# Dispatch by halves of the slots with sums kept in PSUM, and the attention's first q and k loaded in the projections

## The edit

The first quad's q and k have buffers that outlive the projections. The projections' jobs have 1024 tokens instead of 2048, and after the job that follows the first half of them the four heads' 16 loads and four rows of constants are issued on the same queue. In the attention, each later load of one head is issued behind a placing.

The dispatch takes the first 1024 slots for all 32 tiles, then the second. Eight blocks of 128 slots by 256 fill four PSUM banks, in which the products sum over all tiles; ScalarE copies them out once per half. The products follow the logits by three units. The maxima are cut on GpSimd and turned eight tiles at a time, in a PSUM slot of the logits, and copied by ScalarE. The loop is written out in full.

```diff
+def load_head(sp, qt, kt, r, head, parts_q, parts_k, loaded):
+
+    rows = slice(head * HD, (head + 1) * HD)
+    sp.dma_start(qt[r:r + HD, :], parts_q[0, rows, :]).then_inc(loaded, 16)
+    sp.dma_start(kt[r:r + 2 * HD, :], parts_k[:, rows, :]).then_inc(loaded, 16)
+    sp.dma_start(qt[r + HD:r + 3 * HD, :], parts_q[:, rows, :]).then_inc(loaded, 16)
+    sp.dma_start(kt[r + 2 * HD:r + 3 * HD, :], parts_k[0, rows, :]).then_inc(loaded, 16)
...
-    HALF = N // 2
+    HALF = N // 4
...
+                if j == len(jobs) // 2:
+                    sp.wait_ge(minus_set, 1)
+                    for s in stored:
+                        sp.wait_ge(s, 32 * (len(jobs) // 4))
+                    for h in range(4):
+                        load_head(sp, first_q[h // 2], first_k[h // 2], 64 * (h % 2), h, parts_q, parts_k, first_loaded)
+                        sp.dma_start(first_k[h // 2][64 * (h % 2) + ROWS:64 * (h % 2) + ROWS + 3, :], minus[:, :]
+                                     ).then_inc(first_loaded, 16)
             for s in stored:
                 sp.wait_ge(s, 32 * len(jobs) // 2)
+            sp.wait_ge(first_loaded, 16 * 5 * 4)
...
-            load(0)
             sp.wait_ge(set_up, 1)
-            for i in range(2):
-                for j in range(2):
-                    for r in (ROWS, 64 + ROWS):
-                        sp.dma_start(k[i][j][r:r + 3, :], minus[:, :]).then_inc(minus_placed, 16)
-            load(1)
-            placed = 0
-            for quad in range(2, QUADS):
+            for j in range(2):
+                for r in (ROWS, 64 + ROWS):
+                    sp.dma_start(k[1][j][r:r + 3, :], minus[:, :]).then_inc(minus_placed, 16)
+            waiting = [(quad, h) for quad in range(1, QUADS) for h in range(4)]
+            for u in range(NU):
+                place(u)
+                if not waiting:
+                    continue
+                quad, h = waiting[0]
                 over = FIRST_STEP[G * (quad - 1)]
-                while placed < NU and ITEM_STEP["M", placed] < over:
-                    place(placed)
-                    placed += 1
-                sp.wait_ge(st_ready, 4 * over)
-                load(quad)
-            for u in range(placed, NU):
-                place(u)
+                if (u >= 2 if quad == 1 else ITEM_STEP["M", u] >= over):
+                    if h == 0 and quad >= 2:
+                        sp.wait_ge(st_ready, 4 * over)
+                    load(quad, h)
+                    waiting.pop(0)
...
+    HALF_EB = EB // 2
+    UNITS_D = 2 * T
+    LAG, EX, DISP = 3, 4, 3
+    CHUNK = 8
+    CUT_AFTER = {T + CHUNK * j + CHUNK - 1: j for j in range(T // CHUNK)}
+    TURN_AFTER = {min(n + 3, UNITS_D - 1 + LAG): j for n, j in CUT_AFTER.items()}
+    SLOT_ORDER = [what for n in range(UNITS_D + LAG)
+                  for what in [("L", n)] * (n < UNITS_D) + [("T", j) for at, j in TURN_AFTER.items() if at == n]]
+    SLOT_AT = {what: i for i, what in enumerate(SLOT_ORDER)}
...
+        @block.tensor
+        def _(pe):
+            def wait_slot(what):
+                i = SLOT_AT[what] - 2
+                if i < 0:
+                    return
+                before, n = SLOT_ORDER[i]
+                pe.wait_ge(sub_done if before == "L" else c_kept, n + 1)
+
+            def logits(n):
+                half, t = half_of(n)
+                wait_slot(("L", n))
+                for b in range(UNIT // BANK):
+                    at, e0 = slot(("L", n)) + b * BANK, half * UNIT + b * BANK
+                    for i, (xp, pp, c) in enumerate(TERMS):
+                        pe.matmul(ps[:, at:at + BANK], xlnT[:, xp, c, t * P:(t + 1) * P], phi[:, pp, c, e0:e0 + BANK],
+                                  start=(i == 0), stop=False)
+                    mm = pe.matmul(ps[:, at:at + BANK], m.onesb[0:3, :], pb3[0:3, e0:e0 + BANK], start=False, stop=True)
+                mm.then_inc(l_ready, 1)
+
+            def products(n):
+                half, t = half_of(n)
+                pe.wait_ge(d_ready, n + 1)
+                for eb in range(HALF_EB):
+                    if t == 0 and half and eb % 2 == 0:
+                        pe.wait_ge(xa_kept, eb // 2 + 1)
+                    at = (XACC + eb // 2) * BANK + (eb % 2) * D
+                    for i, (dp, xp) in enumerate(((0, 0), (0, 1), (1, 0))):
+                        mm = pe.matmul(ps[:, at:at + D], disp[:, n % DISP, dp, eb * P:(eb + 1) * P], xtok[:, t, xp, :],
+                                       start=(t == 0 and i == 0 and eb % 2 == 0), stop=(t == T - 1 and i == 2 and eb % 2 == 1))
+                mm.then_inc(xa_ready, 1)
+
+            def turn(j):
+                wait_slot(("T", j))
+                pe.wait_ge(c_cut, j + 1)
+                at = slot(("T", j))
+                for t in range(CHUNK):
+                    mm = pe.transpose(ps[0:3 * PS, at + t * P // 2:at + (t + 1) * P // 2].bitcast(BF16),
+                                      m3[j % 2][:, t, :, :].rearrange("p a s -> p (a s)"), m.identb[:, :])
+                mm.then_inc(c_turned, 1)
+
+            for n in range(UNITS_D + LAG):
+                if n < UNITS_D:
+                    logits(n)
+                if n >= LAG:
+                    products(n - LAG)
+                if n in TURN_AFTER:
+                    turn(TURN_AFTER[n])
...
+                    wait(act, xa_ready, v - DISP + 1)
+                    act.wait_ge(d_made, v + 1)
+                    act.copy(disp[:, v % DISP, 0, :], ex[:, v % EX, :]).then_inc(high, 1)
+                if n - LAG in (T - 1, UNITS_D - 1):
+                    half = (n - LAG) // T
+                    act.wait_ge(xa_ready, n - LAG + 1)
+                    for b in range(HALF_EB // 2):
+                        act.activation(xacc[:, HALF_EB * half + 2 * b:HALF_EB * half + 2 * b + 2, :].rearrange("p e d -> p (e d)"),
+                                       ps[:, (XACC + b) * BANK:(XACC + b + 1) * BANK], ACT.Copy,
+                                       scale=1.0 / (D_SCALE * XLN_SCALE)).then_inc(xa_kept, 1)
+                if n in TURN_AFTER:
+                    j = TURN_AFTER[n]
+                    act.wait_ge(c_turned, j + 1)
+                    act.copy(mct[0:3 * PS, j * CHUNK * P:(j + 1) * CHUNK * P],
+                             ps[0:3 * PS, slot(("T", j)):slot(("T", j)) + BANK].bitcast(BF16)).then_inc(c_kept, 1)
...
+            def cut_maxima(j):
+
+                parts = m3[j % 2]
+                pool.wait_ge(mc_made, j + 1)
+                wait(pool, c_turned, j - 1)
+                pool.tensor_copy(parts[:, :, 0, :], mc[:, :, :]).then_inc(c_chain, 1)
+                pool.wait_ge(c_chain, 3 * j + 1)
+                pool.tensor_tensor(mrest[:, :, :], mc[:, :, :], parts[:, :, 0, :], ALU.subtract).then_inc(c_chain, 1)
+                pool.wait_ge(c_chain, 3 * j + 2)
+                pool.tensor_copy(parts[:, :, 1, :], mrest[:, :, :]).then_inc(c_chain, 1)
+                pool.wait_ge(c_chain, 3 * j + 3)
+                pool.tensor_tensor(parts[:, :, 2, :], mrest[:, :, :], parts[:, :, 1, :], ALU.subtract).then_inc(c_cut, 1)
...
-                        dve.scalar_tensor_tensor(xacc[:, eb:eb + 2, :],
-                                                 ps[:, (XACC + pair) * BANK:(XACC + pair + 1) * BANK].rearrange("p (e d) -> p e d", e=2),
-                                                 1.0 / (D_SCALE * XLN_SCALE), xacc[:, eb:eb + 2, :],
-                                                 ALU.mult, ALU.add).then_inc(xa_read, 1)
...
+                if n in CUT_AFTER:
+                    j = CUT_AFTER[n]
+                    tiles = slice(j * CHUNK, (j + 1) * CHUNK)
+                    dve.wait_ge(md_done, 2 * n + 2)
+                    wait(dve, c_cut, j)
+                    dve.tensor_tensor(mc[:, :, :], mcp[:, 0, tiles, :], mcp[:, 1, tiles, :], ALU.max).then_inc(mc_made, 1)
+                if n > 0:
+                    sums(n - 1)
+            sums(UNITS_D - 1)
```

More of the change, by code:

```diff
@@ L397, in project_qkv @@
         cut = sb("cut", [P, 2, 2, HALF], F16)
+        minus = sb("minus", [3, N], F16)
         w_loaded = [sem(f"w_loaded{i}") for i in range(3)]
@@ L403, in project_qkv @@
         v_made, v_kept = sem("v_made"), sem("v_kept")
+        minus_set, first_loaded = sem("minus_set"), sem("first_loaded")
         block = ctx.enter_context(nc.Block())
-        jobs = [(i, oc, hf) for oc in range(DC) for i in range(2) for hf in range(2)]
+        jobs = [(i, oc, hf) for oc in range(DC) for i in range(2) for hf in range(N // HALF)]
         @block.sync
@@ L460, in _ @@
         def _(pool):
+            pool.memset(minus[:, :], -1.0 / M_SCALE).then_inc(minus_set, 1)
             pool.memset(v[:, :, :, HD:VW], 1.0)
@@ L577, with attention @@
 PLACED = 8
-def attention(nc, m, ps, tag, layer, v, attn, parts_q, parts_k, denom_bias):
+def attention(nc, m, ps, tag, layer, v, attn, parts_q, parts_k, denom_bias, first_q, first_k):
     with phase_of(nc, tag) as (ctx, sem, sb):
```

(102 more changed lines are left out.)

48 lines of the change are left out of this document (3 added, 45 removed).

## What the kernel has to compute

```python
x = x + attn_a(layernorm(x))
x = x + ffn(layernorm(x))
x = x + attn_b(layernorm(x))
x = x + ffn(layernorm(x))

def ffn(x):
    logits = (einsum('tzd,ed->tze', x, phi_w) + phi_b).reshape(t, z, n, p)   # n = 64, p = 32
    D = softmax(logits, axis=3)
    C = softmax(logits, axis=2)
    X_tilde = einsum('tznp,tzd->npd', D, x)
    ...
    Y_tilde = einsum('npd,ndH->npH', X_tilde, expert_w) + expert_b[:, None, :]
    return einsum('tznp,npH->tzH', C, Y_tilde)
```

## Baseline

| | us |
|---|---|
| median of 3 runs | 5369.27 (5364.77 to 5371.13) |
| the profiled execution: time / span | 5370.71 / 5369.0 |
| PE / DVE / ACT / POOL busy | 4616.5 / 4386.0 / 3145.5 / 1165.9 |
| granted TensorE clock, mean | 0.938 |

### One profiled run, no edit

The page is one execution under the profiler, slowest core; times in us unless marked ns, Lnnn a source line. Parts: engine busy times, 40 slices in busy tenths (PEclk is TensorE's granted clock), DMA queues, the critical chain, the costliest instruction groups (busy, mean ns, idle before and its releaser), DMA issues. The chain is left out here.

```text
span 5369.0 us, 100628 instructions
## 1 busy us (share of the span) xinstructions
PE 4616.5 (86%) x40558; PEld 2002.0 (37%) x40558; DVE 4386.0 (82%) x5188; ACT 3145.5 (59%) x5959; POOL 1165.9 (22%) x1140
## 2 busy tenths in 40 slices
PE   5389999999997888699883999999999968886998
PEld 2222223222234444355551222232222344443565
DVE  6199998999876999567743999999998679994777
ACT  2167898889993333234331678888899833332433
POOL 0010001100003555244300000011000125552432
PEclk9699999999997999799985999999999979997999
DMA  3100000000000000400011000000000000004000
GB/s 130 59 2 2 11 16 2 25 2 2 2 2 20 0 0 0 141 1 0 0 69 49 2 2 20 7 2 25 2 2 2 2 18 0 0 0 141 9 12 12
DMA packets 65832, 106.38 MB, mean 20 GB/s; under 512 B 8952, under 2 KB 57208, under 8 KB 61310
## 3 DMA queue, kind: packets, MB, share of 16 engines
q1 hardware_dynamic: 65456, 101.08, 5.8%
HBM read 76.73 MB, written 23.08 MB: 19 GB/s over the span
## 5 line engine op out<-in xcount | busy, mean ns | idle before, releaser
L857 DVE TENSOR_REDUCE b_att_mx<-ps 128x2 f32<-128x1024 f32 (+3 forms) x1152 | 1227.8, 1129 | 192.1 <-PE ps L710 98.3
L857 DVE TENSOR_REDUCE a_att_mx<-ps 128x2 f32<-128x1024 f32 (+3 forms) x1152 | 1227.1, 1129 | 186.3 <-PE ps L710 95.1
L814 ACT ACTIVATE b_att_pt<-ps 128x512 f32<-128x512 f32 (+3 forms) x2304 | 1149.0, 560 | 291.9 <-PE ps L746 261.1
L814 ACT ACTIVATE a_att_pt<-ps 128x512 f32<-128x512 f32 (+3 forms) x2304 | 1149.6, 560 | 288.2 <-PE ps L746 256.6
L746 PE MATMUL ps<-b_att_q,b_att_k 51*128 51x512 f16 (+3 forms) x2304 | 707.8, 368 | 27.5 <-DMA b_att_q<-b_att_mt 26.2
L746 PE MATMUL ps<-a_att_q,a_att_k 51*128 51x512 f16 (+3 forms) x2304 | 705.6, 366 | 27.6 <-DMA a_att_q<-a_att_mt 26.2
L710 PE MATMUL ps<-b_att_k,b_att_q 48*128 48x512 f16 (+3 forms) x2304 | 611.3, 374 | 87.3 <-DMA b_att_k<-b_parts_k 53.5
L710 PE MATMUL ps<-a_att_k,a_att_q 48*128 48x512 f16 (+3 forms) x2304 | 606.9, 372 | 90.0 <-DMA a_att_k<-a_parts_k 53.4
L765 PE MATMUL ps<-b_att_pt,b_v 128*17 128x256 f32 (+1 forms) x8704 | 673.6, 382 | 9.8 <-ACT b_att_osb L801 9.1
L765 PE MATMUL ps<-a_att_pt,a_v 128*17 128x256 f32 (+1 forms) x8704 | 670.7, 380 | 9.9 <-ACT a_att_osb L801 9.2
L746 PEld LDWEIGHTS ps<-b_att_q,b_att_k 51*128 51x128 f16 x2304 | 176.2, 94 | 500.0 <-ACT b_att_pt L814 413.1
(11 more groups left out here) (301 smaller groups left out, 7260.2 us busy)
## 6 DMA issues: line engine op xcount, KB each, us to landing
f_exp_w<-in_expert_w SPq DMA_DIRECT2D x64, 256.0 KB, 5.7
g_exp_w<-in_expert_w SPq DMA_DIRECT2D x64, 256.0 KB, 6.0
x<-in_x SPq DMA_DIRECT2D x1, 4096.0 KB, 19.9
a_parts_q<-a_qkv_cut SPq DMA_DIRECT2D x8, 512.0 KB, 3.2
a_parts_k<-a_qkv_cut SPq DMA_DIRECT2D x8, 512.0 KB, 3.6
a_att_k<-a_parts_k SPq DMA_DIRECT2D x16, 256.0 KB
a_att_q<-a_parts_q SPq DMA_DIRECT2D x16, 256.0 KB
b_parts_q<-b_qkv_cut SPq DMA_DIRECT2D x8, 512.0 KB, 3.6
```

The source lines that it names most:

```text
L814: act.activation(pt[:, s % PT_RING, i, 0:width], ps[:, at:at + width], ACT.Exp, scale=unscale).then_inc(pt_ready, 1)
L857: dve.tensor_reduce(mx[u % 2][:, h:h + 2, t, c], both, AX.X, ALU.max).then_inc(ring_read, 1)
```

## Expected

VectorE bounds the dispatch before, TensorE after, at 5.9 us a unit; about 125 us off both dispatches and 80 off both attentions, so 5369 less 205 is 5164 us; predicted 5160 us, range 5085 to 5230 us.

## Timing with the edit

The kernel now needs 3.4% less time.

| | before | after |
|---|---|---|
| median, us | 5369.59 (5364.77 to 5371.13, 4 runs) | 5187.01 (5181.14 to 5190.51, 4 runs) |
| ratio, 95% interval | | 0.9655 (0.9643 to 0.9667) |
| span of the profiled execution | 5369.0 | 5179.4 |

The change makes the kernel 3.4% faster. The page of the kernel after begins with the busy time of each engine; VectorE (DVE) lost 287.5 us of it, from 4386.0, and TensorE (PE) 8 of 4616.5.

What follows compares the result with a forecast made beforehand.

Steps and rivals of the forecast that it cites:

- The other terms of the forecast for the dispatch: In each dispatch: 15 us beside the units' 378 us, and a chain from logits to parts of about 16 to 17 us.
- filling, emptying and turning the maxima: In each dispatch: filling, emptying and four turns that break the double buffering add 15 us to 378 us, giving 393 us.
- The strongest way to the other side: Dispatch chain takes 24 us, unit 7.4, dispatch 490; stalled projections eat the attention's gain; near 5440 us; slower given 0.02.
- its siblings: In each dispatch tile: steps like the last maxima step, about as much again as its 39.4 us, leave VectorE.
- the placing: Front of each attention: TensorE's 25.7 us wait for the first placing should go, without the second quad's loads before it.
- the first wait: Front of each attention: TensorE's 53.4 us wait for the first q and k mostly moves; 15 us credited.
- the credit for the early loads: Front of each attention: 15 of 53 us credited, since the loads make stores of later projection jobs wait.

## Review

### Why the prediction was right, and where it was off

**The main cause: VectorE set the pace of the dispatch, and the change took nearly a third of its work from it.** It was forecast that a unit of the dispatch (1024 slots of one token tile) would go from 7.1 to 5.9 us, with TensorE as the next limit, and that a dispatch would get 60 to 65 us shorter. It got 61 and 63 us shorter; that is 124 of the 190 us between the profiled executions. VectorE was busy 448 of 455 us and is busy 303 of 377, about 5.0 us a unit (305 instructions in the window, five a unit); TensorE is busy 372 of these 377 and sets 6.05 us a unit. That is a little more than the 5.9 forecast, which took TensorE's 381 busy us for 64 units; in the timeline of the kernel before, shown below, products start at 1907.34 and at 1914.54, 7.20 us a unit, and at that pace the 455 us hold 63. That VectorE's load was the cause, and not the loop written out in full or the order by halves, is shown by putting the load back into the new loop: with the additions of the product sums and two small steps per tile, of the old shapes and numbers, back on VectorE (on spare tiles, whose contents nothing reads) a unit took 7.18 us, the kernel 5339 us instead of 5187, and a dispatch 513 us, more than the 500 before the change.

**The other terms of the forecast for the dispatch held too.** From 7.20 to 6.05 us a unit is 74 us in 64 units, and a dispatch got 61 to 63 shorter; the 11 to 13 us between stand against the 15 forecast for filling, emptying and turning the maxima. The run with the load put back shows the same 13 us: at 7.18 us a unit its dispatch took 513, where the old loop at 7.20 took 500. The strongest way to the other side was that the chain from a unit's logits to the two parts that its products read might take 24 us instead of 16 to 17. In the kernel after, the first pass over a unit's logits, the last step of its parts and its products, three units later, read:

```profile
1802.48 1.23 DVE L1105 TENSOR_REDUCE f_disp_md<-ps 128x32 f32<-128x1024 f32 x1 [1.06 <-PE ps L1004]
...
1817.00 2.13 POOL L1087 TENSOR_TENSOR f_disp_disp<-f_disp_ex,f_disp_disp 128x1024 f16<-128x1024 f32 x1 [1.21 <-ACT f_disp_disp L1050]
...
1820.54 2.79 PE L1015 MATMUL ps<-f_xtok,f_disp_disp 128*128 128x256 f16 x24
```

The chain takes 16.7 us (1817.00 + 2.13 - 1802.48), as forecast, and the products start 1.4 us after its end, so three units are just enough.

**Half of the work taken from VectorE was small steps which waited for GpSimd.** The additions were 80.5 us in the first dispatch; the maximum over a tile's two units (L1096) and the last cut of the maxima (L1116) were 35.5 and 39.4. The prediction took 39.4 us for one step of the maxima from the profile, and as much again for its siblings, without asking why a step on 128x32 numbers takes 1.23 us. In the timeline of the kernel before (start us, length us, engine, line) each of the two dear steps ends with GpSimd's operation:

```profile
1902.95 2.13 POOL L1057 TENSOR_TENSOR f_disp_disp<-f_disp_ex,f_disp_disp 128x1024 f16<-128x1024 f32 x1 [1.21 <-ACT f_disp_disp L1004]
1903.98 1.15 DVE L1096 TENSOR_TENSOR f_disp_mc<-f_disp_mcp 128x32 f32<-128x32 f32 x1
...
1906.57 0.13 DVE L1103 TENSOR_TENSOR f_disp_mrest<-f_disp_mc,f_disp_m 128x32 f32<-128x32 f32 x1
1906.61 1.27 DVE L1110 SCALAR_TENSOR_TENSOR f_xacc<-ps,f_xacc 128x512 f32<-128x512 f32 x2
...
1907.07 1.92 POOL L1055 TENSOR_TENSOR f_disp_ex<-f_disp_ex,f_disp_rds 128x1024 f32<-128x1024 f32 x1 [1.99 <-ACT f_disp_rds L996]
...
1907.34 2.79 PE L1034 MATMUL ps<-f_xtok,f_disp_disp 128*128 x24 [1.09 <-DVE f_xacc L1110]
1907.80 1.23 DVE L1116 TENSOR_TENSOR f_disp_m<-f_disp_mrest,f_disp_m 128x32 bf16<-128x32 f32 x1
...
1914.54 2.79 PE L1034 MATMUL ps<-f_xtok,f_disp_disp 128*128 x24 [1.02 <-DVE f_xacc L1110]
```

The step at 1903.98 ends at 1905.13, and GpSimd's operation at 1905.08; the step at 1907.80 ends at 1909.03, GpSimd's at 1908.99. A third step of the same shape with both inputs in SBUF (L1103) falls where GpSimd stands idle, between 1905.08 and 1907.07, and takes 0.13 us. The additions (L1110), which read one input from PSUM, take their usual time. Of the first step the view by source line gives the least, median and longest ns of 32:

```profile
L1096 DVE TENSOR_TENSOR f_disp_mc<-f_disp_mcp x32: 182/1104/1818, 1731.5 to 2179.4; 128x32 f32<-128x32 f32 x32
```

182 ns is the first of them, at 1731.53, two microseconds before GpSimd's first operation of the dispatch (1733.57). The Trainium skill, on the page "SBUF — State Buffer", section "Who interferes with whom", says that a VectorE instruction with two SBUF inputs contends with a GpSimd instruction that reads SBUF, and calls the pair of ports that they share an exclusive lock. The trace agrees: 1.10 us in the median against 0.18. The change joins the maxima of eight tiles at a time, 4 steps in place of 32, and leaves the cut to GpSimd.

**What a relief is worth depends on the floor.** With the additions alone back the kernel took 5220 us, 33 more than after the change; with the small steps as well, 152 more. The additions were 78 us of work per dispatch and lengthened it by 17 (14 and 19 in the two), because 55 of the 78 fell into time in which VectorE now waits for the logits (78.4 us of such waits without the additions, 23.5 with them). The small steps on top, 71 us of work by their rows, lengthened it by another 60 (513.5 - 453.1): with VectorE full, most of it is paid.

**The attention: the placing as forecast, the first wait not.** It was forecast that each attention would gain 40 us: 25.7 because the first placing no longer stands behind the second quad's loads, and 15 of the 53.4 us that TensorE waited for the first q and k. It gained 31 and 32. From the first scores to the first turned scores it went from 48.5 to 25.4 us, 23 less, and in the second attention, by the same views, from 48.9 to 21.8, 27 less; this part was right. The views by source line, of the kernel before and then of the kernel after (least, median and longest ns; first and last start):

```profile
L710 PE MATMUL ps<-a_att_k,a_att_q x2304: 217/386/631, 217.9 to 1613.2; 48*128 48x512 f16 x168, 48*128 48x256 f16 x12, 48*128 48x128 f16 x6, 48*128 48x384 f16 x6
...
L746 PE MATMUL ps<-a_att_q,a_att_k x2304: 216/378/631, 266.4 to 1629.8; 51*128 51x512 f16 x168, 51*128 51x384 f16 x12, 51*128 51x128 f16 x6, 51*128 51x256 f16 x6
```

```profile
L724 PE MATMUL ps<-a_k,a_q x1152: 213/386/632, 211.6 to 1206.1; 48*128 48x512 f16 x168, 48*128 48x256 f16 x12, 48*128 48x128 f16 x6, 48*128 48x384 f16 x6
...
L760 PE MATMUL ps<-a_q,a_k x1152: 216/378/632, 237.0 to 1289.7; 51*128 51x512 f16 x156, 51*128 51x384 f16 x16, 51*128 51x128 f16 x10, 51*128 51x256 f16 x10
```

**The step that failed is the size of the credit for the early loads.** From the start of the projections to the first scores the gain was 6.8 us (217.9 - 78.9 against 211.6 - 79.4) and 5.6 us in the second attention, not 15; and with the first loads back at the attention's start it still was 2.8 and 2.1 us (136.2 against 139.0, 135.9 against 138.0), so the early loads themselves bring some 4 us. The mechanism was the one forecast: the wait moved into the projections. In the kernel after, TensorE no longer stands for the first q and k, but stands 43.5 us in the projections. The queue's timeline there shows the loads between two stores (start us, length us, line):

```profile
113.86 0.80 SPq L427 DMA_DIRECT2D a_parts_q<-a_qkv_cut  x2
114.78 0.37 SPq L394 DMA_DIRECT2D a_q<-a_parts_q  x1
...
126.68 5.03 SPq L397 DMA_DIRECT2D a_k<-a_parts_k  x1
...
138.82 5.21 SPq L397 DMA_DIRECT2D a_k<-a_parts_k  x1
...
144.82 26.20 SPq L427 DMA_DIRECT2D a_parts_q<-a_qkv_cut  x6
```

The loads' issue begins at 114.78, the single issues grow to 5 us each, and the next store is issued only at 144.82; ScalarE gets its buffer back at 168.07, after 48.2 us. With five of the 16 jobs still to be cut, and all of v to come, TensorE stood 43.5 us. Two runs bound it: with the first loads back at the attention's start the kernel took 5188.9 us, 2 more; with them behind the last store of the projections it took 5144.9 us, 42 less, because then they hold up no store and the 28 us of v products run beside them. With the first loads back, the two attentions took 1542.1 and 1537.9 us up to the output projection, still 25 and 29 less than before the change. So most of the 63 us that both gained comes from what that run keeps, above all the order of the later loads and placings, and the early loads as placed gave most of their gain back in the stall that they made.

On the ordering of one queue the Trainium skill, page "DMA: Bandwidth & Descriptors", section "Queues, rings and completion order", says that each DMA engine consumes a queue's descriptors in ring order. The trace agrees: the buffer came free 23 us after the store was issued (168.07 - 144.82), while the median of these 16 stores lands 2.8 us after its issue by the page of the profile.

**The sum.** 125 us for the dispatches were forecast and 124 came; 80 us for the attentions, and 63 came. The predicted 5160 us, rounded down from 5164, is 27 us below the measured median of 5187: 17 of these are the early loads' credit and 4 the rounding. Most of the rest lies between traces and medians: the profiled execution was the fastest of the four, so the spans differ by 190 us and the medians by 183.

**What stays open.** Whether the first loads, some 51 us on the queue, could be made shorter was not tried, nor whether another queue for them would let the stores pass. The small steps were not put back without the additions, and the reverse of putting work back, the old loop with that work taken off VectorE, was not run; so whether the old loop would have gained as much is not shown.

### What to carry to other kernels

When an engine is full, add up its work by line and look for lines whose time does not fit their shape: a 128x32 step at 1.2 us is a wait that the profile books as work, and it pays to look at what the neighbour engine does in those microseconds. Work taken from the full engine is worth its time only down to the next engine's floor, so read that floor from the same window first (here TensorE's 381 of 455 us). And a load moved early on a queue that stores use as well is a wait moved, unless it stands behind the last store that somebody waits for.

### What the runs showed of the hardware that was not expected

A two-input step of VectorE with both inputs in SBUF waits for the end of GpSimd's running operation (which here reads SBUF too), and the profile books the wait as its busy time: 0.18 us alone against a median of 1.10 us for the same maximum on 128x32, and for an addition of 128x512 0.63 us alone against 2.39 us when it began beside GpSimd, where an addition with one input from PSUM took 0.65 us in the mean.

The bias matmul with 3 rows holds TensorE longer than the six matmuls of 128 rows and the same 512 columns beside it: in a unit of the kernel after, from its start at 1920.14 to the next matmul's at 1920.45, 0.31 us, where the six before it took (1920.14 - 1918.75) / 6 = 0.23 us each. At two per unit this is about 0.16 us of the 6.05. Whether the few rows, the step between f16 and bf16 or the weight loads between them make the difference is not shown.
